# Cross-attention kernel: one more V projection moved from the K and V stage into the first group of units

## The diff under test

The sixth tile's second V projection, `v_proj(T - 3, 1)`, leaves the K and V stage and takes the first place in the first group. The four others there move one place on, and the last is made in the third unit. Their high and low parts move on ScalarE and VectorE. In the K and V stage the second first-Q projection moves ahead of a K turn, with the ScalarE and VectorE calls that belong to them.

```diff
 # TensorE, K and V stage
             k_turn(T - 3, 0)
-            v_proj(T - 3, 1)
             first_q_turn(0)
             pe.wait_ge(ctx_lo, T - 1)
             k_proj(T - 2, 0)
+            first_q_proj(1)
             k_turn(T - 3, 1)
-            first_q_proj(1)
             k_proj(T - 2, 1)
 # TensorE, group: after the scores of (tt, h)
                         if first_group and (tt, h) == (0, 0):
                             first_q_turn(2)
-                            v_proj(T - 2, 0)
+                            v_proj(T - 3, 1)
...
                         if first_group and (tt, h) == (0, 3):
+                            v_proj(T - 2, 0)
+                        if first_group and (tt, h) == (1, 0):
                             v_proj(T - 2, 1)
-                        if first_group and (tt, h) == (1, 0):
+                        if first_group and (tt, h) == (1, 2):
                             v_proj(T - 1, 0)
-                        if first_group and (tt, h) == (1, 3):
+                        if first_group and (tt, h) == (2, 3):
                             v_proj(T - 1, 1)
 # ScalarE, K and V stage
-            v_part(T - 3, 1)
             first_q_part(0)
             k_square(T - 2, 0)
+            first_q_square(1)
             k_part(T - 3, 1)
-            first_q_square(1)
 # ScalarE, group
                         if first_group and (tt, h) == (0, 1):
+                            v_part(T - 3, 1)
+                        if first_group and (tt, h) == (1, 0):
                             v_part(T - 2, 0)
-                        if first_group and (tt, h) == (1, 0):
+                        if first_group and (tt, h) == (1, 1):
                             v_part(T - 2, 1)
-                        if first_group and (tt, h) == (1, 1):
+                        if first_group and (tt, h) == (1, 3):
                             v_part(T - 1, 0)
-                        if first_group and (tt, h) == (2, 0):
+                        if first_group and (tt, h) == (3, 0):
                             v_part(T - 1, 1)
 # VectorE, K and V stage
-            v_low(T - 3, 1)
             first_q_low(0)
             k_sum(T - 2, 0)
-            k_low(T - 3, 1)
             k_norm(T - 2, 0)
             first_q_sum(1)
+            k_low(T - 3, 1)
 # VectorE, group
                         if first_group and (tt, h) == (0, 2):
+                            v_low(T - 3, 1)
+                        if first_group and (tt, h) == (1, 1):
                             v_low(T - 2, 0)
-                        if first_group and (tt, h) == (1, 1):
+                        if first_group and (tt, h) == (1, 2):
                             v_low(T - 2, 1)
-                        if first_group and (tt, h) == (1, 2):
+                        if first_group and (tt, h) == (2, 0):
                             v_low(T - 1, 0)
-                        if first_group and (tt, h) == (2, 1):
+                        if first_group and (tt, h) == (3, 1):
                             v_low(T - 1, 1)
```

## The program it belongs to

```python
h = layernorm(x)
q = rmsnorm(split_heads(h   @ q_proj_w.T), q_norm_w)      # 32 heads
k = rmsnorm(split_heads(ctx @ k_proj_w.T), k_norm_w)      # 8 heads, each used by 4 query heads
v =         split_heads(ctx @ v_proj_w.T)
attn = softmax(q @ k.T / sqrt(128) + mask)
x = x + merge_heads(attn @ v) @ o_proj_w.T
h = layernorm(x)
dots = softmax(h @ centroids.T / 0.1); hits = dots > 0.01
dense = h @ weight.T + bias
return x + where(any(hits, 1)[:, None] & any(hits, 0)[assignments][None, :], dense, 0)
```

## Where the time went without the edit

| | before |
|---|---|
| time, median of 3 runs | 471.17 us (471.12 to 472.74) |
| the profiled execution, its own time | 472.36 us |
| its span | 470.5 us |
| mean granted TensorE clock | 0.989 |
| TensorE (PE) busy | 446.2 us, 95% |
| VectorE (DVE) busy | 397.8 us, 85% |
| ScalarE (ACT) busy | 284.8 us, 61% |
| GpSimd (POOL) busy | 254.5 us, 54% |
| TensorE's share of the chain that ended last | 81% |

### One profiled run, no edit

The page is one execution under the profiler, slowest core; times in us unless marked ns, Lnnn a source line. Parts: engine busy times, 40 slices in busy tenths (PEclk is TensorE's granted clock), DMA queues, the critical chain, the costliest instruction groups (busy, mean ns, idle before and its releaser), DMA issues.

```text
span 470.5 us, 8546 instructions
## 1 busy us (share of the span) xinstructions
PE 446.2 (95%) x2129; PEld 205.9 (44%) x2129; DVE 397.8 (85%) x842; ACT 284.8 (61%) x690; POOL 254.5 (54%) x326
## 2 busy tenths in 40 slices
PE   4799999999969999999999999999999999997994
PEld 1255555554424444444444444444444444443441
DVE  5976665578987989999999899999989999998686
ACT  2244443366676677777777777767777776774320
POOL 6733333346665666666566666665666666563200
PEclk9999999999979999999999999999999999999998
DMA  7962002004999999999989999888889897676602
GB/s 246 375 183 89 0 1 89 2 0 102 176 178 150 176 173 195 167 176 176 183 175 176 188 173 169 179 178 180 178 172 187 172 175 138 131 128 118 95 1 91
DMA packets 180520, 68.73 MB, mean 146 GB/s; under 512 B 167632, under 2 KB 167760, under 8 KB 180368
## 3 DMA queue, kind: packets, MB, share of 16 engines
q1 hardware_dynamic: 180496, 68.45, 70.8%
HBM read 26.22 MB, written 1.05 MB: 58 GB/s over the span
## 4 chain that ended last, share of the span: by engine, by line
PE 81%; DVE 8%; issue 4%; POOL 3%; ACT 2%; DMA 1%; DVEq 0%; SPq 0%; POOLq 0%
PE o_proj L481 17%; PE pv L464 16%; PE scores L448 15%; PE q_turn L434 7%; PE scores L332 7%; PE q_proj L434 7%; PE o_proj L332 3%; PE pv L332 3%; DVE w_parts L843 2%; PE scores L573 2%; PE q_proj L332 2%; DVE stage L1029 1%; POOL stage L1278 1%; PE scores L338 1%; DMA stage<-in_wk 1%
## 5 line engine op out<-in xcount | busy, mean ns | idle before, releaser
L1278 POOL TENSOR_SCALAR stage<-ring,inv_total 128x512 f16<-128x512 f32 x128 | 96.5, 754 | 118.9 <-DVE inv_total L1016 118.6
L738 ACT ACTIVATE ring<-ring,neg_max 128x512 f32<-128x512 f32 x128 | 92.3, 721 | 79.1 <-DVE neg_max L1023 79.1
L1029 DVE SCALAR_TENSOR_TENSOR stage<-ring,inv_wide,stage 128x512 f16<-128x512 f32 x128 | 125.8, 983 | 2.7 <-POOL stage L1278 2.6
L448 PE MATMUL scores<-kT,qT 128*128 (+1 forms) x384 | 104.3, 381 | 2.0 <-DMA qT<-stage 2.0
L1023 DVE CUSTOM_DVE_ANT_0 ring<-scores,mask 128x512 f32<-128x512 f32 x128 | 87.3, 682 | 20.2 <-PE scores L448 20.1
L464 PE MATMUL pv<-ctx_mem,vals 128*128 128x512 f16 x384 | 95.3, 386 | 1.8 <-DVE stage L843 1.7
L481 PE MATMUL o_proj<-w_parts,stage 128*128 128x512 f16 x384 | 92.3, 379 | 2.9 <-DVE stage L843 1.9
L1223 POOL TENSOR_TENSOR w_parts<-stage,w_parts 128x512 f16<-128x512 f32 (+1 forms) x68 | 79.2, 1166 | 6.0 <-issue 0.9
L464 PEld LDWEIGHTS pv<-ctx_mem,vals 128*128 (+1 forms) x384 | 37.9, 99 | 48.9 <-issue 5.5
L481 PEld LDWEIGHTS o_proj<-w_parts,stage 128*128 128x128 f16 x384 | 37.2, 98 | 49.0 <-DVE stage L843 2.9
L448 PEld LDWEIGHTS scores<-kT,qT 128*128 128x128 f16 x384 | 37.6, 98 | 47.6 <-DMA qT<-stage 2.5
(11 more groups left out here) (106 smaller groups left out, 510.8 us busy)
## 6 DMA issues: line engine op xcount, KB each, us to landing
stage<-in_wq SPq DMA_DIRECT2D x36, 256.0 KB, 3.8
stage<-in_wo SPq DMA_DIRECT2D x32, 256.0 KB, 3.9
stage<-in_wk SPq DMA_DIRECT2D x8, 256.0 KB, 5.8
ctx_mem<-stage SPq DMA_TRANSPOSE x128, 3.2
stage<-in_wv SPq DMA_DIRECT2D x4, 256.0 KB, 5.1
ring<-in_wv SPq DMA_DIRECT2D x4, 256.0 KB, 6.4
acc<-in_x SPq DMA_DIRECT2D x1, 1024.0 KB, 9.4
stage<-in_ctx SPq DMA_DIRECT2D x1, 1024.0 KB, 5.2
```

Source lines behind the costliest of these rows:

```text
L448: last = nc.tensor.matmul(S[h][:], qT[:, tt, a, h * P:(h + 1) * P], kT[:, s, b * TB:(b + 1) * TB, ds(g, 1), :].rearrange("p t o k -> p t ( ...
L738: nc.scalar.activation(ring[:, h], ring[:, h], ACT.Exp, bias=neg_max[:, h:h + 1], scale=-1.0, accum_out=total[:, h:h + 1]).then_inc(exp_re ...
L1029: nc.vector.scalar_tensor_tensor(probs[:, h, LO], ring[:, h], inv_wide[:, h:h + 1], probs[:, h, HI], ALU.mult, ALU.subtract).then_inc(p_lo, 1)
L1278: nc.gpsimd.tensor_scalar(probs[:, h, HI], ring[:, h], inv_total[:, h:h + 1], P_SCALE, ALU.mult, ALU.mult).then_inc(p_hi, 1)
```

## Forecast, written ahead of the run

TensorE was taken to bound the kernel where the change acts. The split at 129.6 us plus 13.6 us of work gave 143.2, the old time; a clock fall added 2.9 us: 474.1 us, range 470.6 to 476.6.

## On the chip

The kernel now needs 0.9% more time.

| | before | after |
|---|---|---|
| time, median of 4 runs each, on one chip | 471.34 us (471.12 to 472.74) | 475.91 us (475.29 to 476.35) |
| ratio after to before | | 1.009, 95% interval 1.0073 to 1.0107 |
| the profiled execution: own time, span | 472.36, 470.5 us | 475.29, 473.5 us |
| its mean granted clock | 0.989 | 0.992 |
| TensorE busy | 446.2 us | 445.4 us |

The change makes the kernel slower by 4.6 us, 0.9%. TensorE has as much work as before.

What follows compares the result with a forecast made beforehand.

Steps and rivals of the forecast that it cites:

- TensorE bounds the stretch, and its work stays the same: TensorE, busy from 72 to 132.5 us, keeps its work; only idle stretches and clock can move the end.
- Of the 2.6 us that leave the K and V stage, 0.9 us reach the first group: K and V stage: TensorE waits some 1.7 us for the normalised Q, so about 0.9 of 2.6 us is gained.
- The first P·V product waits nearly 4 us for the split, until 129.6 us: First group: TensorE reaches the product near 125.9 us and idles nearly 4 us until VectorE's third-unit split, about 129.6.
- a term of the sum: Third-unit split on VectorE: some delay from later scores, added to 129.45 less 0.9 plus 0.6, making about 129.6 us.
- 13.6 us of work follow instead of 11.1, so the new wait eats what the old gaps give back: First product to Q projection: 129.6 and 13.6 give 143.2 us, the old time, though gaps of 1.96 and 1.75 go.
- The clock falls as in the old profile and costs 2.9 us more: After the new 4 us wait: the clock falls as after the old gaps, adding 2.9 us, to 474.1 us.
- The rival that the forecast named: The clock holds through the new wait at the first product: about 471.3 us, no change; chance of the same time 0.35.

Runs made afterwards that it cites:

- the kernel with the late places and no move: The changed kernel with `v_proj(T - 3, 1)` put back into the K and V stage, the other four projections left where the change has them: 476.81 us, ratio 1.0118.

## Review

### Why the prediction came out as it did

The forecast was 474.1 us, slower by 0.6%; the measured time is 475.91 us, slower by 0.9%. The main cause is the place of one VectorE call. The low part of the eighth tile's first V half (`v_low(T - 1, 0)`) frees the PSUM bank that the first P·V product writes; the change moved it from the second unit's third head to the third unit's first. With that call alone moved in the kernel before, the time went from 471.38 to 474.86 us, and with the last V projection put behind the wait as well, as the change has it, to 475.57 us. With the call put back one head in the changed kernel, it went from 475.91 to 472.03 us, and with all V splits early and the projection still moved it was 469.70 us, 1.8 us faster than the kernel before.

Point by point:

- *TensorE bounds the stretch, and its work stays the same.* That held. The Q projection behind the second P·V product began at 143.17 us before and at 146.19 after, and 327.3 us follow it in both, so the difference between the profiled executions lies ahead of it, in waits and clock.
- *Of the 2.6 us that leave the K and V stage, 0.9 us reach the first group.* That held: TensorE waits 1.57 us for the normalised Q (1.7 expected), and from the sixth tile's second K projection to the first scores it takes 22.98 us instead of 23.78, 0.8 us less.
- *The first P·V product waits nearly 4 us for the split, until 129.6 us.* It waited 4.23 us, until 130.91. Of the 1.3 us, 0.46 was there ahead of all that the change touches. For most of the rest, a term of the sum was too small: the forecast, which saw VectorE held up by its own chain and not by TensorE, left some 0.45 us for later scores, but VectorE waited 0.87 us for the fourth scores of the second unit, which TensorE made late because of its own wait of 1.71 us there. The forecast named that wait but gave it no size. ScalarE had the high part ready at 128.20, but VectorE came to its half at 130.09, behind a sum of squares, a maximum and a probability split. The Trainium skill ("TensorE: Matmul & The Clock Gate", "Architectural detail: the array is 16× 32×32, not 1× 128×128") has ScalarE and VectorE take their instructions strictly in order; this trace agrees: in those 1.9 us VectorE did what stood ahead of the split in its list, and idled 0.22 us of them for another result of ScalarE's.
- *13.6 us of work follow instead of 11.1, so the new wait eats what the old gaps give back.* That held: with the split one head earlier this stretch took 13.6 us (128.77 to 142.36) at the full clock. In the changed kernel it took 15.28 us, 1.68 more.
- *The clock falls as in the old profile and costs 2.9 us more.* This is the step that was mis-sized, on both sides. After the change, the fall cost 1.68 us in the profiled execution (granted clock 0.67 from 130.9 to 136.0 us). For the kernel before, the forecast took the fall of 2.95 us from the profiled execution, which took 472.36 us, but added the new one to the median of 471.17 us, as if a median execution had the whole old fall too. In 31 further runs of the kernel before, those at a mean granted clock of 0.998 took 469.88 to 470.35 us and those at 0.985 to 0.989 took 471.71 to 472.91 us. In 15 of the 31 the mean was 0.995 or 0.998: of some 470 us these lost, with rounding, at most 2.6 us to the clock in the whole execution, less than that one fall, while the changed kernel's four runs all stood at 0.989 to 0.992.

Profile to profile the change costs 2.93 us. That this is the forecast's 2.9 us is luck: the product came 0.85 us later than forecast and the start 0.46 us later, and the clock cost 1.2 us less. Median to median it costs 4.57 us. Of the 1.64 us between the two, 1.02 is the old profile standing above its median and 0.62 the new one standing below its own. That these are all in the clock fits the clocks of the runs, but no profile of a median execution shows it.

The Trainium skill says of the clock ("TensorE: Matmul & The Clock Gate", "What's actually happening") that the array is slow by default, that activity releases it, and that where the change falls varies from run to run. The traces agree: in these stretches half rate came only after TensorE had idled, and the mean clock of the kernel before ran from 0.985 to 0.998 in different executions.

The rival that the forecast named, a clock that holds through the wait, with no change in time, did not come: after 4.23 us the clock fell. With the split one head earlier, which cut the wait to 2.40 us, it held at 1.00 in the profiled execution, and the kernel took 472.03 us in the median.

### What to carry to other kernels

When work moves from one stage into another, follow each buffer that it passes through to the next reader of that buffer: here the move with all splits kept early took 1.8 us less than the kernel before, but shifting the other projections and their splits on put the last use of a bank behind the point where its next user stood. The place of one 0.7 us call on an engine that lagged behind TensorE was worth 3.5 us. When a forecast takes a loss from a profile's rows, it should start from that execution's own time, not from the median.

### What the runs showed of the hardware

The length of a wait alone did not tell whether TensorE's clock would fall. In the profiled executions it held at 1.00 after a wait of 2.40 us (the split one head earlier) and one of 2.62 us (the last V projection ahead of the wait), but fell after one of 2.19 us (granted clock 0.63 from 106.4 to 111.0 us in the kernel with the late places and no move), after 1.96 and 1.75 us with 0.8 us of work between them (0.52), and after 4.23, 5.07 and 7.64 us. One execution of a kernel need not be like the next: the kernel before took 469.88 to 472.91 us, a spread of 3 us against the 4.57 us that the change costs by the medians, and the shortest were those at the highest mean clock. That mean is only a rough sign of a fall that costs time: with all splits early it was 0.995, though the clock was 1.00 from 72 to 460 us and lower (0.72) only in the last 8 us, where TensorE worked for 2.
